# Router scratch in a PSUM bank, and the z product held until the slots are computed

## The diff under test

The probabilities, keys, maxima of keys, the rest and the positions are views of columns 128 to 303 and 384 to 391 of `psG[1]`, where they were SBUF tiles; `sm`, `mx`, `top2`, `one1`, `one2`, `chosen`, `prefix` and `rank` stay in SBUF. The weights of the last sequence get an SBUF tile of their own. The z product's second block waits for the slots in place of the count.

```diff
-        mx, sm, top2, key1, key2 = [sb(f"r1_{i}", [P, NTB]) for i in range(5)]
-        pr, eq, key, one1, one2, rest, pos = [sb(f"r8_{i}", [P, NTB, NE]) for i in range(7)]
+        mx, sm, top2 = [sb(f"r1_{i}", [P, NTB]) for i in range(3)]
+        one1, one2, weight = [sb(f"r8_{i}", [P, NTB, NE]) for i in range(3)]
...
         psA, psH, psP, psE, psG = ps[0:2], ps[2:4], ps[4], ps[5], ps[6:8]
+        pr, eq, key, rest, pos = [psG[1][:, P + i * NTB * NE:P + (i + 1) * NTB * NE].rearrange(
+            "p (t e) -> p t e", e=NE) for i in range(5)]
+        key1, key2 = [psG[1][:, 3 * P + i * NTB:3 * P + (i + 1) * NTB] for i in range(2)]
...
-                            pe.wait_ge(*((s_sum, b * 2), (s_count, b))[j])
+                            pe.wait_ge(*((s_sum, b * 2), (s_slot, b * 2))[j])
...
-                    dve.scalar_tensor_tensor(out=pr[:], in0=pr[:], scalar=0.5, in1=wide(sm), op0=ALU.mult,
+                    dve.scalar_tensor_tensor(out=pr, in0=pr, scalar=0.5, in1=wide(sm[:]), op0=ALU.mult,
...
-                    dve.tensor_tensor(key[:], eq[:], rank[:], ALU.mult).then_inc(s_route, 1)
+                    dve.tensor_tensor(key, eq, rank[:], ALU.mult).then_inc(s_route, 1)
...
-                    dve.scalar_tensor_tensor(out=rest[:], in0=one1[:], scalar=-2.0, in1=pr[:], op0=ALU.mult,
+                    dve.scalar_tensor_tensor(out=rest, in0=one1[:], scalar=-2.0, in1=pr, op0=ALU.mult,
...
-                        dve.tensor_tensor(eq[:], one2[:], wide(top2), ALU.mult).then_inc(s_combined, 1)
+                        dve.tensor_tensor(weight[:], one2[:], wide(top2[:]), ALU.mult).then_inc(s_combined, 1)
...
-                                                     scalar=pr[:, t, e:e + 1], in1=y_dense[:, t, :], op0=ALU.mult,
+                                                     scalar=weight[:, t, e:e + 1], in1=y_dense[:, t, :], op0=ALU.mult,
```

More of the change, by code:

```diff
@@ L843, in post @@
                     act.wait_ge(s_route, b * NROUTE + 2)
-                    act.activation(pr[:], pr[:], ACT.Exp).then_inc(s_route_exp, 1)
+                    act.activation(pr, pr, ACT.Exp).then_inc(s_route_exp, 1)
                     for q in range(2):
@@ L1289, in wide @@
                 def wide(v):
-                    return v[:].rearrange("p (t o) -> p t o", o=1).broadcast_to([P, NTB, NE])
+                    return v.rearrange("p (t o) -> p t o", o=1).broadcast_to([P, NTB, NE])
                 for b in range(NB):
@@ L1308, in post @@
                     dve.wait_ge(s_route, done + 1)
-                    dve.tensor_tensor(pr[:], lg, wide(mx), ALU.subtract).then_inc(s_route, 1)
+                    dve.tensor_tensor(pr, lg, wide(mx[:]), ALU.subtract).then_inc(s_route, 1)
                     yield b
                     dve.wait_ge(s_route_exp, b + 1)
-                    dve.tensor_reduce(sm[:], pr[:], AX.X, ALU.add).then_inc(s_route, 1)
+                    dve.tensor_reduce(sm[:], pr, AX.X, ALU.add).then_inc(s_route, 1)
                     dve.wait_ge(s_route, done + 3)
@@ L1321, in post @@
                         dve.wait_ge(s_scattered, b * 2 * NTB * 16)
-                    dve.tensor_reduce(top1, pr[:], AX.X, ALU.max).then_inc(s_route, 1)
+                    dve.tensor_reduce(top1, pr, AX.X, ALU.max).then_inc(s_route, 1)
                     dve.wait_ge(s_route, done + 6)
-                    dve.tensor_tensor(eq[:], pr[:], xs[:, :, D:ROW].broadcast_to([P, NTB, NE]), ALU.is_equal).then_inc(s_route, 1)
+                    dve.tensor_tensor(eq, pr, xs[:, :, D:ROW].broadcast_to([P, NTB, NE]), ALU.is_equal).then_inc(s_route, 1)
                     dve.wait_ge(s_route, done + 7)
                     yield b
-                    dve.tensor_tensor(key[:], eq[:], rank[:], ALU.mult).then_inc(s_route, 1)
+                    dve.tensor_tensor(key, eq, rank[:], ALU.mult).then_inc(s_route, 1)
                     dve.wait_ge(s_route, done + 8)
-                    dve.tensor_reduce(key1[:], key[:], AX.X, ALU.max).then_inc(s_route, 1)
+                    dve.tensor_reduce(key1, key, AX.X, ALU.max).then_inc(s_route, 1)
                     dve.wait_ge(s_route, done + 9)
@@ L1333, in post @@
                     yield b
-                    dve.scalar_tensor_tensor(out=rest[:], in0=one1[:], scalar=-2.0, in1=pr[:], op0=ALU.mult,
+                    dve.scalar_tensor_tensor(out=rest, in0=one1[:], scalar=-2.0, in1=pr, op0=ALU.mult,
                                              op1=ALU.add).then_inc(s_route, 1)
                     dve.wait_ge(s_route, done + 11)
-                    dve.tensor_reduce(top2[:], rest[:], AX.X, ALU.max).then_inc(s_route, 1)
+                    dve.tensor_reduce(top2[:], rest, AX.X, ALU.max).then_inc(s_route, 1)
                     dve.wait_ge(s_route, done + 12)
-                    dve.tensor_tensor(eq[:], rest[:], wide(top2), ALU.is_equal).then_inc(s_route, 1)
+                    dve.tensor_tensor(eq, rest, wide(top2[:]), ALU.is_equal).then_inc(s_route, 1)
                     dve.wait_ge(s_route, done + 13)
                     yield b
-                    dve.tensor_tensor(key[:], eq[:], rank[:], ALU.mult).then_inc(s_route, 1)
+                    dve.tensor_tensor(key, eq, rank[:], ALU.mult).then_inc(s_route, 1)
                     dve.wait_ge(s_route, done + 14)
-                    dve.tensor_reduce(key2[:], key[:], AX.X, ALU.max).then_inc(s_route, 1)
+                    dve.tensor_reduce(key2, key, AX.X, ALU.max).then_inc(s_route, 1)
                     dve.wait_ge(s_route, done + 15)
@@ L1349, in post @@
                         yield b
-                        dve.tensor_tensor(key[:], one1[:], xs[:, :, D:ROW].broadcast_to([P, NTB, NE]), ALU.mult).then_inc(
+                        dve.tensor_tensor(key, one1[:], xs[:, :, D:ROW].broadcast_to([P, NTB, NE]), ALU.mult).then_inc(
                             s_combined, 1)
-                        dve.tensor_tensor(eq[:], one2[:], wide(top2), ALU.mult).then_inc(s_combined, 1)
+                        dve.tensor_tensor(weight[:], one2[:], wide(top2[:]), ALU.mult).then_inc(s_combined, 1)
                         dve.wait_ge(s_combined, 2)
-                        dve.tensor_tensor(pr[:], key[:], eq[:], ALU.add).then_inc(s_combined, 1)
+                        dve.tensor_tensor(weight[:], key, weight[:], ALU.add).then_inc(s_combined, 1)
                         yield from hidden(b, 0)
@@ L1372, in post @@
                     counts = bases[OFF[g]] if start else count
-                    dve.tensor_tensor(pos[:], rk, counts[:].rearrange("p (o e) -> p o e", o=1).broadcast_to([P, NTB, NE]),
+                    dve.tensor_tensor(pos, rk, counts[:].rearrange("p (o e) -> p o e", o=1).broadcast_to([P, NTB, NE]),
                                       ALU.add).then_inc(s_slot_at, 1)
@@ L1377, in post @@
                         s_count, 1)
-                    dve.tensor_tensor(key[:], pos[:], one1[:], ALU.mult).then_inc(s_slot_at, 1)
+                    dve.tensor_tensor(key, pos, one1[:], ALU.mult).then_inc(s_slot_at, 1)
                     dve.wait_ge(s_slot_at, b * 5 + 2)
-                    dve.tensor_tensor(eq[:], pos[:], one2[:], ALU.mult).then_inc(s_slot_at, 1)
+                    dve.tensor_tensor(eq, pos, one2[:], ALU.mult).then_inc(s_slot_at, 1)
                     yield b
-                    dve.tensor_reduce(slot[:, 0, :], key[:], AX.X, ALU.add).then_inc(s_slot_at, 1)
+                    dve.tensor_reduce(slot[:, 0, :], key, AX.X, ALU.add).then_inc(s_slot_at, 1)
                     dve.wait_ge(s_slot_at, b * 5 + 3)
-                    dve.tensor_reduce(slot[:, 1, :], eq[:], AX.X, ALU.add).then_inc(s_slot_at, 1)
+                    dve.tensor_reduce(slot[:, 1, :], eq, AX.X, ALU.add).then_inc(s_slot_at, 1)
                     dve.wait_ge(s_slot_at, b * 5 + 5)
```

## The computation

```python
scores = jax.nn.softmax(xf @ gate_w.T, axis=-1)          # 8 experts
_, idx = jax.lax.top_k(scores, TOP_K)                    # the best two
weights = jnp.take_along_axis(scores, idx, axis=-1)
cw = jnp.zeros((N, E)).at[jnp.arange(N)[:, None], idx].add(weights)
...
routed = jnp.einsum('ned,ne->nd', y, cw)
```

## Where the time went without the edit

| what | value |
|---|---|
| time, median of 3 (lowest to highest) | 4893.95 us (4886.51 to 4903.38) |
| the profiled execution, its time and its span | 4885.84 us, 4884.1 us |
| VectorE busy | 4258.4 us (87%) |
| TensorE matmuls busy | 4105.8 us (84%) |
| ScalarE busy | 3579.8 us (73%) |
| GpSimd busy | 3566.1 us (73%) |
| `dBx` on GpSimd (L610), 1024 times | 2461.3 us, 2448 ns each |
| scan on VectorE (L1245), 2048 times | 2399.9 us, 1207 ns each |
| one sequence in mid-run: slots written (L1386) | starts at 1996.10 us |
| the z product after it (L1005), its first two matmul pairs | from 2015.55 us |
| its later matmuls | from 2018.95 us |

### One profiled run, no edit

The page is one execution under the profiler, slowest core; times in us unless marked ns, Lnnn a source line. Parts: engine busy times, 40 slices in busy tenths (PEclk is TensorE's granted clock), DMA queues, the critical chain, the costliest instruction groups (busy, mean ns, idle before and its releaser), DMA issues. The chain is left out here.

```text
span 4884.1 us, 76499 instructions
## 1 busy us (share of the span) xinstructions
PE 4105.8 (84%) x21374; PEld 2848.5 (58%) x21374; DVE 4258.4 (87%) x6070; ACT 3579.8 (73%) x6521; POOL 3566.1 (73%) x2235
## 2 busy tenths in 40 slices
PE   3788888888888888888888888888888888888878
PEld 2455555555656665656665555666565666656565
DVE  5898999988989898999899899989899888897782
ACT  4777667777776777777787777778777787777754
POOL 4677677766666677777788777778778887688865
PEclk7899999999999999999999999999999999999999
DMA  2122422434344334333333333333344543455654
GB/s 91 46 90 88 113 87 78 115 117 139 117 129 127 102 104 119 95 109 105 100 92 111 113 94 99 109 108 97 102 116 115 138 135 115 131 146 157 181 166 113
DMA packets 348901, 550.96 MB, mean 113 GB/s; under 512 B 39345, under 2 KB 197170, under 8 KB 348354
## 3 DMA queue, kind: packets, MB, share of 16 engines
q1 hardware_dynamic: 279650, 448.40, 30.4%
q0 software_dynamic: 47616, 65.17, 6.6%
q10 hardware_dynamic: 21216, 32.51, 1.8%
HBM read 432.26 MB, written 180.80 MB: 126 GB/s over the span
## 5 line engine op out<-in xcount | busy, mean ns | idle before, releaser
L610 POOL TENSOR_TENSOR dBx<-dtx,Bbc 128x1024 f32<-128x1024 f32 x1024 | 2461.3, 2448 | 525.3 <-DVE hs L1245 507.8
L1245 DVE TENSOR_TENSOR_SCAN hs<-ps,dBx 128x512 f32<-128x512 f32 x2048 | 2399.9, 1207 | 212.9 <-ACT ps L776 122.7
L776 ACT ACTIVATE ps<-dt,A 128x512 f32<-128x512 f32 x2048 | 1393.8, 689 | 435.8 <-DVE hs L1245 388.8
L988 PE MATMUL ps<-ident,hs 128*128 128x128 f32 x8192 | 1271.1, 286 | 466.7 <-DVE acc L1261 345.3
L988 PEld LDWEIGHTS ps<-ident,hs 128*128 128x128 f32 x8192 | 953.7, 145 | 943.6 <-DVE acc L1261 592.5
L1261 DVE SCALAR_TENSOR_TENSOR acc<-ps,C_tok,acc 128x512 f32<-128x512 f32 x1664 | 1181.5, 736 | 161.2 <-PE ps L988 147.4
L645 POOL DMA_INDIRECT X_slots<-xs,slots x248 | 247.7, 999 | 272.5 <-DVE slots L1386 205.3
L669 POOL DMA_INDIRECT fx<-Y_slots,slots x224 | 354.0, 1580 | 70.9 <-issue 41.0
L953 PE MATMUL ps<-xnT,w_in 128*128 128x512 f32 x512 | 273.7, 656 | 81.0 <-DVE xc L1234 80.2
L1234 DVE SCALAR_TENSOR_TENSOR xc<-ps,conv_w,xc 128x511 f32<-128x511 f32 (+2 forms) x384 | 286.0, 745 | 45.3 <-ACT xc L740 31.3
L1152 PE MATMUL ps<-xsT,wx 128*128 128x128 f32 x2432 | 314.3, 278 | 5.2 <-ACT xsT L870 4.2
(11 more groups left out here) (222 smaller groups left out, 6350.8 us busy)
## 6 DMA issues: line engine op xcount, KB each, us to landing
Bbc<-B_scratch SPq DMA_DIRECT2D x512, 256.0 KB
wx<-in_experts SPq DMA_DIRECT2D x304, 384.0 KB
Y_slots<-zeros SPq DMA_DIRECT2D x228, 256.0 KB, 4.6
xin<-X_slots SPq DMA_DIRECT2D x304, 128.5 KB
Y_slots<-xin SPq DMA_DIRECT2D x304, 128.0 KB
xt<-in_x SPq DMA_DIRECT2D x32, 512.0 KB, 4.7
shared<-xt ACTq DMA_DIRECT2D x30, 512.0 KB
fx<-shared SPq DMA_DIRECT2D x28, 512.0 KB, 5.2
```

The lines of the kernel that those rows point to most:

```text
L610: pool.tensor_tensor(dBx[u % 3][:], dtx[b % 2][:, 2 * h:2 * h + 2, :], Bbc[g % NBB][:, n % CH:n % CH + 1, :].broadcast_to([P, 2, T]), ALU. ...
L776: act.activation(psA[s % 2][:], dt[b % 2][:, j, :], ACT.Exp, scale=A[:, j, n:n + 1]).then_inc(s_dA, 1)
L988: i = pe.transpose(psH[w % 2][:, j * P:(j + 1) * P], hs[(n * CT + j) % NHB][:, t * P:(t + 1) * P], ident[:])
L1245: dve.tensor_tensor_scan(hs[s % NHB][:], psA[s % 2][:], dBx[s // 2 % 3][:, s % 2, :], 0.0, ALU.mult, ALU.add).then_inc(s_scan, 1)
```

## Measured

Run time stayed within half a per cent, down by 0.25%.

| | before | after |
|---|---|---|
| time, median (lowest to highest), 15 runs each | 4894.91 us (4881.88 to 4903.38) | 4879.94 us (4867.95 to 4894.65) |
| the profiled execution, its time and its span | 4885.84 us, 4884.1 us | 4879.34 us, 4877.6 us |
| VectorE busy | 4258.4 us | 4230.3 us |
| ScalarE busy | 3579.8 us | 3579.0 us |
| GpSimd busy | 3566.1 us | 3566.2 us |

The ratio is 0.9975, 95% interval [0.9965, 0.9986]: 15 us of the median, 0.25%. VectorE is busy 28.1 us less.

A forecast was written before the change was run, and what follows sets the result against it. VectorE, 87% busy, was taken to bound the kernel where the change acts. Of 42 us of stalls, 26 us would come off VectorE, two thirds reaching the end: 17 us less, 4877 us, between 4855 and 4898 us.

The forecast's parts named there:

- The stall: Router operations on VectorE: one on SBUF tensors alone waits until GpSimd's operation is over; two groups average 687 and 835 ns.
- the subtraction of the maximum: Router operation at L1309, reading PSUM: taken as the sign that PSUM operands avoid the wait, at 192 ns.
- The 16 us of short stalls: Product at L1317: a PSUM operand takes it from 687 to 190 ns in 32 sequences, 16 us of VectorE.
- The long stalls: L1334 and L1327: five stalls of some 5 us, partly moving to the masks' sum at L1360; some 2 us off each.
- VectorE's total: VectorE time removed: 10 us from the five late stalls and 16 us from L1317, so 26 us.
- The share that reaches the end: VectorE is idle 13% of the span, so some two thirds of its 26 us shorten the kernel: 17 us.
- its two likely outcomes: Whole kernel's time: faster by over 0.3%, chance 0.52, or within 0.3%, chance 0.41.
- The z product's wait: New wait before the z product costs nothing: the slots are written 19 us before it starts.
- The way to end slower: VectorE meets later `dBx` products, or small PSUM chains take 50 ns more each, 40 us; about 4912 us, chance 0.07.

## Looking back

### Why the prediction was right in its sum, and where a step was off

**The main cause of the 15 us** (ratio 0.9975, [0.9965, 0.9986]) is VectorE time: small router operations that read two SBUF tensors no longer wait for GpSimd's `dBx` products. VectorE's busy time fell from 4258.4 to 4230.3 us. That this is the cause is shown from both sides. With the remaining sums of masks moved to PSUM too, the kernel took 0.9924 [0.9906, 0.9942] of the time before; with 34 us of needless VectorE work put in sequences 24 to 30 in place of the stalls it was back at 0.9996 [0.9988, 1.0005]. Most of the 15 us comes from the long stalls, of about 5 us, in sequences 24 to 30. With these shortened and the short stalls left as they were, the kernel took 11.3 us less than before at an equal granted clock (standard error 1.6), where the whole change took 14.9 us less (1.7). The stretch from the router's start in sequence 24 to that in 31 went from 1097.34 to 1085.39 us.

**The stall** was forecast as: a VectorE operation on SBUF tensors alone waits until GpSimd's operation is over. The forecast took the subtraction of the maximum, which reads PSUM and took 192 ns, as its sign that PSUM operands are spared; but none of its 32 began inside a `dBx` product in the kernel before, so it showed nothing either way. The change shows it: 23 of the 32 products by the softmax sum began inside a `dBx` product there, and the longest took 200 ns. The runs also sharpen it: for these operations the inputs decide. With the exponentials put back in SBUF and the product written to PSUM, the product still took 674 ns on average, against 199 with one input in PSUM; and reductions, with one input, kept their 160 to 199 ns in every kernel. This is the exclusive lock of the Trainium skill's page "SBUF — State Buffer", section "SBUF: two separate sides": a VectorE operation with two SBUF inputs and a GpSimd operation that reads SBUF exclude each other, for the whole of the one that came first. The trace agrees for the single product: the early stall ended at 281.05 us, where GpSimd's ended at 281.00. One input in SBUF isn't always safe, though: a scalar addition on 1x56 elements, from SBUF to SBUF, took 0.18 us at the median of seven, and 2.69 us in one that ended at 4700.14 us, 0.06 us behind a `dBx` product. Once it took 2.59 us in the changed kernel too.

**The 16 us of short stalls**, at the product of the probabilities by the softmax sum, were forecast from the mean, 687 to 190 ns, and came off: 22.0 us became 6.4. **The long stalls** were forecast to move, in part, to the sum of the two masks, and to leave some 3 us there in each of five sequences. That held in three of the five: the masks' sum took 3.28, 3.38 and 3.29 us. In a fourth it took 0.83 us, and in the fifth the chain now passes without a stall, so 15.6 us came off these five where 10 were forecast. And there was a sixth long stall before, of 5.6 us at the running sums in the last sequence with scattering; it wasn't in the sum, and moved to the masks' sum too (4.98 us). The stall that was left out and the ones that didn't return nearly cancel in what is left, 14.8 us against some 16 forecast, but not in what came off: all stalls of sequences 24 to 30 together (what their durations exceed 0.19 us by) went from 31.9 to 14.8 us.

**VectorE's total** was forecast as 26 us, and is 28.1. **The share that reaches the end** was taken as two thirds, from its 13% of idle time, without a row that bears on it; it is 15 of 28, so nearly half was lost and not a third. The total sized too low and the share sized too high offset each other, and that the sum, 17 us, came so near to 15 is in part luck. Of its two likely outcomes the forecast gave more to a gain of over 0.3% (0.52 against 0.41 for within 0.3%), and 0.25% was measured. The runs don't bear out one share for all of VectorE's time: at an equal granted clock the removed long stalls gave back 11.3 us of 11.5, and the short ones 1.7 us of 9.7 and 3.5 of 14.5. Needless work gives 0.6 to 1.0, by what one takes: 21 and 23 us at an equal granted clock for 34 us of work, 27 us and 22 us in the stretch where it was put, and some 35 us by the ratios alone (0.9997 and 0.9996 against 0.9924).

**The z product's wait** (TensorE's next writer of that PSUM bank now waits for the slots) was forecast to cost nothing. No run changed it alone. In the whole profile after, the slots' last step starts at most 13.3 us behind the router's start, and the z product never less than 28 us behind it, so the new wait was over each time.

**The way to end slower** was that small operations on PSUM take 50 ns more. They take little: the comparison with the maximum went from 194 to 199 ns, reductions into PSUM from 186 to 199. (The 4912 us given for this way doesn't follow from its terms: 40 us on top of 4877 make 4917.) Nor did VectorE run into new stalls early on in the changed kernel; with the softmax sum alone in PSUM it did, at the comparison, which went from 194 to 322 ns.

**What stays open** is what the short stalls of sequences 0 to 23 gave, and why added early work costs more than removed early stalls give back. Putting the exponentials back in SBUF raised the ratio from 0.9963 [0.9946, 0.9980] to 0.9988 [0.9977, 1.0000], 12 us for 14.5 us of VectorE, with intervals that overlap; at an equal clock it is 3.5 us with a standard error of 2.0. In sequences at a granted clock of 0.99 to 1.00 (2.4 GHz nearly all the time) the period fell by 0.7 us, for 0.6 us less of VectorE, while the granted clock went from 0.99 to 1.00; at 0.95 to 0.98 sequences of this kind took some 2 to 4 us more (sequence 14 of the kernel before 146.30 us at 0.95), and nothing of the size of 0.6 us can be read from them. Sequences 18 and 19, before and then after:

```profile
core 0: us, DVE busy (x), PEclk, DMA share, GB/s
...
2853.49:2997.12 143.63, 130.28 (x183) 0.99 0.37 105
2997.12:3140.68 143.56, 130.27 (x184) 0.99 0.35 105
```

```profile
core 0: us, DVE busy (x), PEclk, DMA share, GB/s
...
2857.65:3000.51 142.86, 129.64 (x183) 1.00 0.36 106
3000.51:3143.39 142.88, 129.65 (x184) 1.00 0.36 106
```

### What to carry to other kernels

Where VectorE and GpSimd both work all the time, look for small VectorE operations whose mean is well above their shortest: each may wait for a GpSimd product many times its own length. The median can hide it, as the product by the softmax sum waited in 25 of 32 sequences (shortest 191, mean 687, median 800 ns). One input in PSUM frees such an operation, but the wait goes to the next one in the chain that reads two SBUF tensors, so the whole chain has to be freed: here the half-freed chain gave 0.25 to 0.4%, and the freed one 0.76%. To learn what an engine's microsecond is worth at a place, add harmless work there and take its time.

### What the runs showed of the hardware

A VectorE operation can wait through two GpSimd products. In a late sequence of the kernel before, two `dBx` products ran back to back from 4508.27 us, 5.24 us together. The operation on two SBUF tensors started at 4508.47 us and ended at 4513.57 us, with the second; the end of the first didn't let it in. The records have the two products overlap: each is 2.94 us long, the second starts 0.65 us before the first ends. So they don't say whether the access was handed on past a waiting operation or never given up in between.

Nor does the wait begin where a product's record begins. The longest stall of the kernel before, 5.88 us, started 0.58 us ahead of the first product, which is three times what the operation takes, and still ended with the second:

```profile
4339.11 1.55 POOL L669 DMA_INDIRECT fx<-Y_slots,slots  x1 [0.30 <-issue]
4339.51 5.88 DVE L1334 SCALAR_TENSOR_TENSOR r<-r,r 128x32 f32<-128x32 f32 x1
4340.09 5.24 POOL L610 TENSOR_TENSOR dBx<-dtx,Bbc 128x1024 f32<-128x1024 f32 x2
```

By these records the VectorE operation came first, and it wasn't let through: that is against the rule cited above that the first one has the access, unless the product took it ahead of its record. An indirect DMA of GpSimd was under way at its start. It isn't enough by itself: in the sequence of the pair above, a comparison of two SBUF tensors ran inside one in its usual time, 0.70 us ahead of the products.

```profile
4507.28 1.55 POOL L669 DMA_INDIRECT fx<-Y_slots,slots  x1 [0.30 <-issue]
...
4507.57 0.19 DVE L1331 TENSOR_TENSOR r<-rank,r 128x32 f32<-128x32 f32 x1
```

The Trainium skill's page "SBUF — State Buffer", section "Who interferes with whom", holds it likely that a two-input operation takes only the read side of the shared ports, and that the writing of descriptors needs the other; this pair of lines agrees with it. The 5.88 us stall doesn't by itself speak against it, as its first 0.58 us can be the indirect DMA's doing or that of a product that took the access before its record starts, and no run parts the two.
